# Swin block on one Trainium2 core: the first unit normalized ahead of the weights, tables on GpSimd, constants on two queues, two MLP units prepared in attention's drain

## The chip, the core and the metric

The kernel runs on one core of one Trainium2 chip. A core has TensorE (PE, matmuls, and PEld, its weight loads), VectorE (DVE), ScalarE (ACT), GpSimd (POOL) and SyncE (SP, which only issues transfers here), and 16 DMA engines that move data for all queues. The engines run their own instruction streams and wait for each other on semaphores. The metric is the device time of one execution in microseconds (us); lower is better.

## The reference

One Swin transformer block with shifted windows on x of shape (16, 56, 56, 48), fp32, 6 heads of 8 channels, windows of 7 by 7:

```python
xn = _ln(x, norm1_g, norm1_b)
xs = jnp.roll(xn, (-3, -3), axis=(1, 2))          # windows of 7x7 = 49 tokens
qkv = (xw @ qkv_w + qkv_b).reshape(-1, 49, 3, 6, 8).transpose(2, 0, 3, 1, 4)
attn = jnp.einsum('bhnd,bhmd->bhnm', q * SCALE, k) + rpb[None]      # relative position bias
attn = softmax(attn + MASK)                        # -100 between regions of the shifted image
out = einsum('bhnm,bhmd->bnhd', attn, v).reshape(-1, 49, 48) @ proj_w + proj_b
x1 = x + roll(window_reverse(out), (3, 3))
h = _ln(x1, norm2_g, norm2_b)
h = gelu(h @ fc1_w + fc1_b) @ fc2_w + fc2_b        # 48 -> 192 -> 48, exact gelu
return x1 + h
```

## The kernel before

The 1024 windows are worked in 64 units of 16 windows (784 tokens, laid as 112 partitions by 7 by 48). All 64 units of x and of the residual stay in SBUF (`xres`). fp32 precision is kept by splitting operands into a high and a low half in fp16 or bf16 and summing the products. There are two phases, each its own block, with a barrier of all engines between them.

**Attention phase.** Every engine's stream is written as `step(t, ...)`, called for t = -3 to 68 by `attention_phase`; a step holds work of several units at different depths: layer norm sums of unit t+3, normalization and transposes of unit t+2 (`ln_variance_scalar`, `ln_rsqrt`, `ln_scale`, `ln_high`, `ln_low`), projections of t+1, scores of t, softmax and value products of t-1 and t-2, output projection and residual of t-3, the second norm's centring, squares and sums of t-4 and t-5. So the order of instructions on an engine is fixed by hand, and a wait holds everything behind it on that engine.

Before the steps run the constants must be made. All transfers are issued by SP: x of unit 0, weights (97 rows of 736), shifts, gains and identity (counted by `s_const`), x of unit 1, bias and mask tables, w2 and b2 (counted by `s_tabs`), x of units 2 and 3. PE multiplies the norm's shifts into the weights (L559, L560). DVE then runs step(-3), `prepare_weights` (L899 to L931: scale, rearrange, split into `wh` and `wl`), step(-2), and `prepare_tables` (L939 to L946: four mask kinds plus bias in three fp16 tables `bs_h`, `bt_h`, `bt_l`, and w2's halves). POOL first clears `KAh`, `Qh` and `Vb` (L405 to L409), then takes its part of the first unit's norm. ACT evicts the first K projection (KM, L461) after the variance of unit 1 (L250), which needs DVE's sum of squares (L245).

**MLP phase.** Per unit POOL centres and scales x1 (`xc` L1017, `mxn` L1026), ACT and DVE make its two halves (L1051, L1141), SP issues a DMA transpose to `hT` (L1003), PE makes the hidden layer (L1072 to L1078), ACT the gelu (L1041), DVE its low half (`gl`, L1133), PE the second matmul (L1087 to L1097), DVE adds the residual (L1155), SP stores. The transpose is three units ahead of the matmuls. The second norm's rstd is a square root on ACT and one Newton step on DVE (`refine`, L208 to L211): for units 0 to 6 late in the attention phase, for units 7 to 63 in the MLP phase's step -1.

## Time and profile before

| | |
|---|---|
| time, median of 3 runs | 1015.25 us (1012.13 to 1016.6) |
| profiled execution | 1012.1 us, span 1010.3 us |
| mean granted PE clock | 0.986 of full speed |
| PE, DVE, ACT, POOL busy | 935.3, 897.6, 763.1, 782.2 us |

Attention runs from the start to 802 us, the MLP phase from there to the end; the profile cuts the span in 40 slices of 25 us, and there PE is busy for 1, 4 and 8 tenths of the first three slices, then 9 or more everywhere but around the change of phase (slices 31 to 33: 8, 4 and 8) and in the last (8). In a timeline row the first number is the start in us from the start of the span, the second how long it took, then engine, line, operation, the tile written and those read, partitions by elements; in brackets the idle time before it and what ended it. Rows that are alike and follow each other are merged (x2), their times with the gaps between them. "SPq" is SP issuing a transfer.

### The profile page before, as it was taken

What the parts mean: (1) busy time and instruction counts of PE and PEld (TensorE: products, weight loads), DVE (VectorE), ACT (ScalarE), POOL (GpSimd) and SP (SyncE); (2) the same over time, 40 slices, a digit from 0 to 9 for tenths busy, and PEclk for the clock granted to TensorE, in tenths of its full rate; (3) what the DMA queues carried; (4) which work ended last, traced back from release to release, by engine and by line L of the source; (5) the groups of instructions that cost most, each with busy time, mean ns of one, the idle gap of its engine ahead of it and who ended that gap; (6) DMA issues with size and microseconds to landing.
All of it is one profiled execution on the core that took longest, in us unless ns stands there. A gap on an engine that the chain in (4) does not pass through costs nothing. (4 is left out here: it accounts for less than half of the span.)

```text
span 1010.3 us, 45295 instructions
## 1 busy us (share of the span) xinstructions
PE 935.3 (93%) x16004; PEld 752.3 (74%) x16004; DVE 897.6 (89%) x2029; ACT 763.1 (76%) x1734; POOL 782.2 (77%) x971
## 2 busy tenths in 40 slices
PE   1489999999999999999999999999998489999998
PEld 0258888888888888888888888888887346666665
DVE  5668999999999999999999999999996599999997
ACT  0368888888888888888888888888886445555554
POOL 6348888888888888888888888888886667776772
PEclk9999999999999999999999999999999689999999
DMA  2023332222222222222222223222222045555554
GB/s 58 12 70 77 79 79 66 68 76 77 76 66 68 77 76 76 66 70 76 76 75 66 70 76 76 74 67 72 75 67 58 1 90 116 118 114 118 119 111 109
DMA packets 139237, 77.32 MB, mean 77 GB/s; under 512 B 105923, under 2 KB 138980, under 8 KB 139190
## 3 DMA queue, kind: packets, MB, share of 16 engines
q1 hardware_dynamic: 139190, 76.69, 30.9%
q8 instruction: 30, 0.49, 0.2%
q14 instruction: 17, 0.14, 0.0%
HBM read 10.48 MB, written 9.63 MB: 20 GB/s over the span
## 5 line engine op out<-in xcount | busy, mean ns | idle before, releaser
L415 POOL TENSOR_TENSOR pl<-p 113x294 f16<-113x294 f32 x512 | 347.8, 691 | 53.5 <-ACT p L486 42.5
L811 DVE TENSOR_REDUCE rowmax<-banks 113x12 f32<-113x588 f32 x256 | 192.4, 752 | 46.2 <-PE banks L634 45.9
L651 PE MATMUL banks<-Qh,KAg 128*128 128x147 f16 x2048 | 218.1, 228 | 0.0
L486 ACT ACTIVATE p<-banks 113x294 f32<-113x294 f32 x512 | 207.1, 418 | 11.6 <-PE banks L651 7.7
L651 PEld LDWEIGHTS banks<-Qh,KAg 128*128 128x128 f16 x2048 | 166.7, 97 | 31.2
L667 PE MATMUL banks<-Vb,p 113*128 113x36 f16 x3072 | 183.7, 180 | 0.9 <-POOL pl L415 0.9
L667 PE MATMUL banks<-Vb,pl 113*128 113x36 f16 x1536 | 169.2, 180 | 0.0
L667 PEld LDWEIGHTS banks<-Vb,p 113*128 113x128 bf16 x3072 | 161.9, 97 | 1.1 <-POOL pl L415 1.1
L1041 ACT ACTIVATE gel<-banks 128x448 f32<-128x448 f32 (+1 forms) x192 | 91.2, 511 | 88.0 <-PE banks L1073 86.5
L620 PE MATMUL banks<-bs_h,idt 113*128 113x294 f16 x512 | 146.6, 294 | 10.4 <-DVE rowmax L811 2.4
L620 PE MATMUL banks<-bt_h,idt 113*128 113x294 f16 x512 | 148.3, 290 | 2.5 <-DMA Qh<-mT 1.9
L634 PE MATMUL banks<-KAh,QAg 128*128 128x147 f16 x1024 | 148.6, 230 | 0.0
L620 PE MATMUL banks<-bt_l,idt 113*128 113x294 f16 x512 | 147.7, 288 | 0.0
L255 POOL TENSOR_TENSOR rstd<-var,mhalf 112x7 f32<-112x7 f32 x64 | 95.3, 1489 | 41.5 <-ACT var L250 41.0
L667 PEld LDWEIGHTS banks<-Vb,pl 113*128 113x128 f16 x1536 | 126.4, 96 | 0.0
L634 PEld LDWEIGHTS banks<-KAh,QAg 128*128 128x128 f16 x1024 | 101.0, 99 | 21.2 <-issue 0.4
L1133 DVE TENSOR_TENSOR gl<-gel 128x448 f16<-128x448 f32 (+1 forms) x192 | 112.8, 615 | 2.9 <-ACT gel L1041 2.8
L1026 POOL TENSOR_TENSOR mxn<-xc,refined 112x336 f32<-112x336 f32 x57 | 74.7, 1311 | 36.3 <-DVE htok L1141 27.4
L445 POOL TENSOR_TENSOR otok<-on,otok 113x384 f16<-113x384 f32 x64 | 59.9, 935 | 50.4 <-ACT otok L544 50.4
L568 PE MATMUL banks<-xT,wh 97*128 97x392 f16 x256 | 87.7, 343 | 8.0 <-DVE KA L784 6.9
L827 DVE TENSOR_TENSOR on<-banks,rsum 49x192 f32<-49x192 f32 x256 | 90.2, 352 | 3.9
L569 PE MATMUL banks<-xT,wl 97*128 97x392 f16 x256 | 87.1, 340 | 0.0
(150 smaller groups left out, 2688.4 us busy)
## 6 DMA issues: line engine op xcount, KB each, us to landing
Qh<-QAB SPq DMA_DIRECT2D x192, 98.0 KB, 2.2
Vb<-Vn SPq DMA_DIRECT2D x256, 54.0 KB, 2.1
xres<-in_x SPq DMA_DIRECT2D x64, 147.0 KB, 2.2
KAh<-KA SPq DMA_DIRECT2D x192, 49.0 KB, 1.9
out_y<-ybuf SPq DMA_DIRECT2D x64, 147.0 KB, 2.1
Qh<-mT SPq DMA_DIRECT2D x128, 4.6 KB, 2.2
hT<-htok SPq DMA_TRANSPOSE x48, 2.8
w<-in_weights SPq DMA_DIRECT2D x1, 278.9 KB
```

The costliest lines, as they stand in the source:

```text
L255: nc.gpsimd.tensor_tensor(rstd[:, :], var[:, :], mhalf[:, :], ALU.pow).then_inc(s_pow, 1)
L415: nc.gpsimd.tensor_tensor(pl[p % 4][:, :, :, 0:N].rearrange("p a w n -> p (a w) n"), p32[p % 4][:, :, :, 0:N].rearrange("p a w n -> p (a w ...
L486: nc.scalar.activation(p32[p % 4][:, :, :, 0:N].rearrange("p a w n -> p w a n"), src, ACT.Exp, scale=1.0 / SB).then_inc(s_exp, 1)
L568: nc.tensor.matmul(bank[:, 0:HALF], wh[:, col:col + FULL], tok, start=True, stop=False)
L620: nc.tensor.matmul(bank[:, 0:2 * COLS].rearrange("p (w n) -> p w n", w=2), idt[0:AP_, :], src, start=start, stop=False, skip_group_check=True)
L634: i = nc.tensor.matmul(bank[:, w * COLS:(w + 1) * COLS], QAg[upar][:, 2 * p + w, :, :].rearrange("p g n -> p (g n)"), KAh[upar][:, :, 2 * ...
L651: i = nc.tensor.matmul(bank[:, w * COLS:(w + 1) * COLS], KAg[upar][:, 2 * p + w, :, :].rearrange("p g n -> p (g n)"), Qh[upar][:, level, : ...
L667: i = nc.tensor.matmul(dst, pr[:, hp, :, :].rearrange("p w n -> p (w n)"), v, start=(k == 0), stop=(k == 2))
L811: nc.vector.tensor_reduce(rowmax[:, 2 * p:2 * p + 4, :].rearrange("p (k w) a -> p k (w a)", k=2), sc[0:AP_, :, 0:2 * COLS].rearrange("p k ...
L827: i = nc.vector.tensor_tensor(dst, o[:, :, :, 0:HD], rs.unsqueeze(3).to_broadcast([N, 4 * HP, G, HD]), ALU.mult)
L1041: nc.scalar.activation(gel[par][:, k, 0:cols], hb[:, 0:cols], ACT.Gelu, scale=1.0 / (SX * SWT)).then_inc(s_g, 1)
L1133: nc.vector.tensor_tensor(gl[par][:, k, 0:cols], gel[par][:, k, 0:cols], g_high(par)[:, k, 0:cols], ALU.subtract).then_inc(s_gl, 1)
```

## The change

- The first unit's norm is moved ahead: in `attention_phase` step(-2) now runs before the weights. DVE's early clears are cut in two functions and called inside step(-3) and step(-2), behind the sums.
- Constants on two queues: shift, gain and identity are issued by ACT, before its first activation. SP issues x of unit 0, the weights, x of unit 1, then the rest.
- The tables move from DVE to GpSimd: ACT scales mask and bias once, POOL makes the three tables in four instructions over all kinds. POOL clears `KAh` at first, `Qh[0]` and `Vb` later, and DVE clears `Qh[1]` in `prepare_weights`. In `prepare_weights` what K, Q and V need comes first and raises `s_prep` at once.
- `w32`, `wqkv`, `w2f`, bias and mask lie in the buffers that the MLP phase uses for `hT` and `htok`.
- The second norm's rstd is made in three parts, units 0 to 6 (early), 7 to 58 (middle), 59 to 63 (last): half variance and square root of the first 59 units at once in step 65, Newton for the early ones on DVE in the same step (before: step 66), the middle's products on POOL, the last's on DVE in MLP step 1.
- Two MLP units (FRONT = 2) are prepared in attention's steps 65 to 67: centring and scaling on POOL, halves on ACT and DVE, transposes by SP. The clears of `htok` move into step 64, those of `gel` and `gl` to POOL.

```diff
+LATE = UNITS - 5
+FRONT = 2
@@ attention_phase
             step(-3, 1, False)
+            step(-2, 0, False)
             if weights:
                 weights()
-            step(-2, 0, False)
             if tables:
                 tables()
@@ sync
             load(0, 0)
-            for dst, src in ((w32, weights), (shift, shifts), (gain, gains), (idt, ident)):
-                sp.dma_start(dst[:], src).then_inc(s_const, 16)
+            sp.dma_start(w32[:], weights).then_inc(s_const, 16)
             load(1, 1)
...
+                if isinstance(t, int) and UNITS + 2 <= t < UNITS + 2 + FRONT:
+                    u = t - UNITS - 2
+                    sp.wait_ge(s_mlo, done(u))
+                    mlp_transpose(sp, u)
@@ gpsimd
             for k in KAh:
-                nc.gpsimd.memset(k[:, :, :, :], 0.0)
-            for k in Qh:
-                nc.gpsimd.memset(k[:, :, :, :, :], 0.0)
-            for k in Vb:
-                i = nc.gpsimd.memset(k[:, :, :, :, :], 0.0)
+                i = nc.gpsimd.memset(k[:, :, :, :], 0.0)
             i.then_inc(s_vz, 1)
...
+                if isinstance(t, int) and t == UNITS + 1:
+                    for u in range(FRONT):
+                        mlp_centre(pool, u, u % 2)
                 if exists(t - 2):
                     ...
+                if isinstance(t, int) and t == UNITS + 1:
+                    pool.wait_ge(s_rstd2, 1)
+                    for u in range(FRONT):
+                        mlp_scale(pool, u, u % 2)
+            def prepare_tables():
+                nc.gpsimd.memset(Qh[0][:, :, :, :, :], 0.0).then_inc(s_vz, 1)
+                pool.wait_ge(s_scaled, 1)
+                bias = [rpb32[:, k:k + 1, :].to_broadcast([AP_, 4, COLS]) for k in range(2)]
+                nc.gpsimd.tensor_tensor(bs_h[:, :, :], mask32[:, :, :], bias[0], ALU.add)
+                link(nc.gpsimd.tensor_tensor(bt_h[:, :, :], mask32[:, :, :], bias[1], ALU.add))
+                link(nc.gpsimd.tensor_tensor(mask32[:, :, :], mask32[:, :, :], bias[1], ALU.add))
+                nc.gpsimd.tensor_tensor(bt_l[:, :, :], mask32[:, :, :], bt_h[:, :, :], ALU.subtract).then_inc(s_tables, 1)
+                for k in Vb:
+                    i = nc.gpsimd.memset(k[:, :, :, :, :], 0.0)
+                i.then_inc(s_vz, 1)
@@ scalar
+            for dst, src in ((shift, shifts), (gain, gains), (idt, ident)):
+                act.dma_start(dst[:], src).then_inc(s_const, 16)
...
+                if isinstance(t, int) and t == UNITS + 2:
+                    for u in range(FRONT):
+                        mlp_high(act, u, u)
             def tables():
+                act.wait_ge(s_tabs, NTABS)
+                nc.scalar.activation(mask32[:, :, :], mask32[:, :, :], ACT.Copy, scale=SB)
+                nc.scalar.activation(rpb32[:, :, :], rpb32[:, :, :], ACT.Copy, scale=SB).then_inc(s_scaled, 1)
                 act.wait_ge(s_prep, 1)
@@ vector
-                    nc.vector.tensor_scalar(var_e[:, :, :], sqsum2[:, 0:EARLY, :], 1.0 / C, EPS, ALU.mult, ALU.add).then_inc(s_var2, 1)
+                    dve.wait_ge(s_sqsum2, LATE)
+                    half_variance(slice(0, LATE)).then_inc(s_var2, 1)
...
-                if isinstance(t, int) and t == UNITS + 2:
+                if isinstance(t, int) and t == UNITS + 1:
                     dve.wait_ge(s_std2, 1)
-                    refine(link, ...)
+                    link(invert_deviation(early))
+                    link(square_times_variance(nc.vector, early, link))
+                    refined(early).then_inc(s_rstd2, 1)
+                if isinstance(t, int) and UNITS + 2 <= t < UNITS + 2 + FRONT:
+                    mlp_low(dve, t - UNITS - 2, t - UNITS - 2)
             def prepare_weights():
+                nc.vector.memset(Qh[1][:, :, :, :, :], 0.0).then_inc(s_vz, 1)
...
-            def prepare_tables():
-                dve.wait_ge(s_tabs, NTABS)
-                for k, (hi, lo) in enumerate(((bs_h, None), (bt_h, bt_l))):
-                    for a in range(4):
-                        ...
@@ MLP phase, vector
-            nc.vector.tensor_scalar(var2[:, :, :], sqsum2[:, EARLY:UNITS, :], 1.0 / C, EPS, ALU.mult, ALU.add).then_inc(s_var2, 1)
+            half_variance(last).then_inc(s_var2, 1)
+            invert_deviation(middle).then_inc(s_rstd2, 1)
...
-                if isinstance(t, int) and t == -1:
+                if isinstance(t, int) and t == 1:
                     dve.wait_ge(s_std2, 2)
-                    refine(link, var2[:, :, :], ...)
-                    clear_pads()
+                    link(invert_deviation(last))
+                    link(square_times_variance(nc.vector, last, link))
+                    refined(last).then_inc(s_rstd2, 1)
+                if isinstance(t, int) and t == 2:
+                    dve.wait_ge(s_newton_p, 2)
+                    refined(middle).then_inc(s_rstd2, 1)
```

On DVE at the start of the program, before (`w` is w32, the weights as loaded; names after "waits" are semaphores; rows between the pieces are left out):

```order
L900 TENSOR_TENSOR w<-w,banks 1x384 [waits preparation_chain]
L901 TENSOR_SCALAR w<-w,gain 96x304 [waits preparation_chain]
...
L245 TENSOR_REDUCE sqsum<-sq 112x7 [waits squared]
L225 TENSOR_REDUCE ssum<-xres 112x7 [waits mean_ready,x_loaded1]
L270 SCALAR_TENSOR_TENSOR xtok<-xn,xtok 112x7x48 [waits x_high_ready]
L939 TENSOR_TENSOR p_0<-mask,rpb 113x147 [waits tables_loaded]
L940 TENSOR_SCALAR bs_h<-p_0 113x147 [waits preparation_chain]
```

And now, at the same place (`hT_all` holds the weights and `wqkv`):

```order
L290 TENSOR_REDUCE sqsum<-sq 112x7 [waits squared]
...
L270 TENSOR_REDUCE ssum<-xres 112x7 [waits mean_ready,x_loaded1]
L315 SCALAR_TENSOR_TENSOR xtok<-xn,xtok 112x7x48 [waits x_high_ready]
L1002 MEMSET Qh 128x4704
L1003 MEMSET hT_all 97x256
L1004 MEMSET hT_all 1x2 [waits preparation_chain]
...
L1012 TENSOR_TENSOR hT_all<-hT_all,banks 1x304 [waits shift_products]
L1013 TENSOR_SCALAR hT_all<-hT_all,gain 96x304 [waits preparation_chain]
```

The sum of unit 1 (which waits for x of unit 1), the low half of unit 0 and a clear of 4704 elements now stand ahead of the weights; the tables are gone from DVE.

On POOL at the end of the attention phase, before (L442 centres units 61, 62 and 63; L445 is the low half of unit 63's attention output):

```order
L442 TENSOR_TENSOR xc<-xres,nmean 112x336 [waits residual_squared,residual_added]
L445 TENSOR_TENSOR otok<-on,otok 113x8x48 [waits o_high_ready]
L442 TENSOR_TENSOR xc<-xres,nmean 112x336 [waits residual_squared,residual_added] x2
L950 UNCONDITIONAL_BRANCH
L1010 UNCONDITIONAL_BRANCH [waits barrier_Pool_Activation_PE_DVE_SP_gather]
```

And now:

```order
L491 TENSOR_TENSOR xc<-xres,nmean 112x336 [waits residual_squared,residual_added]
L238 TENSOR_TENSOR xc<-xres,nmean 112x336 x2
L497 TENSOR_TENSOR otok<-on,otok 113x8x48 [waits o_high_ready]
L243 TENSOR_TENSOR xn<-xc,rstd 112x336 [waits mlp_centred,residual_rstd_ready]
L243 TENSOR_TENSOR sq<-xc,rstd 112x336 [waits mlp_centred]
L491 TENSOR_TENSOR xc<-xres,nmean 112x336 [waits residual_squared,residual_added] x2
L1045 UNCONDITIONAL_BRANCH
```

MLP units 0 and 1 are centred ahead of the last attention low half and scaled behind it, ahead of the last two centrings of the residual.

## Rows read from the trace of the kernel before

**Rows 1.** Two stretches: length, busy PE, PEld, DVE, ACT, POOL, PE clock, DMA

```profile
799.00:810.00 11.00, 0.00 (x0) 0.00 (x0) 7.87 (x21) 4.33 (x8) 7.97 (x10) 0.50 0.13 26
836.00:900.00 64.00, 63.43 (x1115) 40.12 (x1114) 63.89 (x107) 36.76 (x88) 44.99 (x44) 1.00 0.52 116
```

**Rows 2.** DMA, 13 to 15.5 us: packets, MB, share; x's second load: landing

```profile
q1 hardware_dynamic: 52, 0.06, 6.9%
...
xres<-in_x SPq DMA_DIRECT2D x1, 147.0 KB, 10.7
```

**Rows 3.** Timeline of PE and ACT in the start

```profile
15.55 1.32 PE L559 MATMUL banks<-w,shift 48*97 48x304 f32 x2 [15.55 <-DMA idt<-in_ident]
31.64 0.48 PE L568 MATMUL banks<-xT,wh 97*128 97x392 f16 x1 [1.02 <-ACT xT L538]
...
37.43 0.21 ACT L250 ACTIVATE var<-sqsum 112x7 f32<-112x7 f32 x1 [5.57 <-DVE sqsum L245]
37.55 0.57 ACT L461 ACTIVATE KM<-banks,lorow 128x392 f16<-128x392 f32 x1
40.79 0.47 ACT L266 ACTIVATE xtok<-xn 112x336 f16<-112x336 f32 x1
```

**Rows 4.** Timeline of DVE in the start

```profile
1.03 0.91 DVE L756 MEMSET QAg<- 128x1024 uint32 x1 [1.03 <-PEq L1263]
18.27 0.48 DVE L899 TENSOR_TENSOR w<-w,banks 1x304 f32<-1x304 f32 x1 [7.89 <-PE banks L560]
25.50 0.45 DVE L245 TENSOR_REDUCE sqsum<-sq 112x7 f32<-112x336 f32 x1
29.20 0.53 DVE L270 SCALAR_TENSOR_TENSOR xtok<-xn,xtok 112x336 f16<-112x336 f32 x1 [2.85 <-ACT xtok L266]
29.65 0.30 DVE L939 TENSOR_TENSOR p<-mask,rpb 113x147 f32<-113x147 f32 x1
36.60 0.31 DVE L946 SCALAR_TENSOR_TENSOR w2l<-w2f,w2h 128x144 f16<-128x144 f32 x1
36.82 0.49 DVE L245 TENSOR_REDUCE sqsum<-sq 112x7 f32<-112x336 f32 x1
```

**Rows 5.** Timeline of POOL in the start

```profile
4.89 7.98 POOL L407 MEMSET Qh<- 128x4704 f16 x2
12.81 3.02 POOL L409 MEMSET Vb<- 128x1728 f16 x2
26.33 1.50 POOL L255 TENSOR_TENSOR rstd<-var,mhalf 112x7 f32<-112x7 f32 x1 [9.71 <-ACT var L250]
```

**Rows 6.** POOL's `mxn` in the MLP phase, 840 to 1000 us

```profile
L1026 POOL TENSOR_TENSOR mxn<-xc,refined x51: 1285/1292/1413, 841.1 to 991.3; 112x336 f32<-112x336 f32 x51
```

**Rows 7.** Timeline of all engines in the drain

```profile
794.96 0.91 POOL L445 TENSOR_TENSOR otok<-on,otok 113x384 f16<-113x384 f32 x1 [1.49 <-ACT otok L544]
798.24 0.75 POOL L442 TENSOR_TENSOR xc<-xres,nmean 112x336 f32<-112x336 f32 x1 [2.37 <-ACT sq L504]
...
799.08 0.46 DVE L208 RECIPROCAL rstd_e<-std_e 112x49 f32<-112x49 f32 x1
```

**Rows 8.** Timeline of all engines in the MLP phase's first steps

```profile
807.00 1.33 SPq L1003 DMA_TRANSPOSE hT<-xtok  x1
...
806.01 0.97 DVE L1141 SCALAR_TENSOR_TENSOR xtok<-mxn,xtok 112x336 f16<-112x336 f32 x1 [0.72 <-ACT xtok L1051]
...
809.67 2.64 DVE L208 RECIPROCAL rstd<-std 112x399 f32<-112x399 f32 x1
812.34 0.81 DVE L209 TENSOR_TENSOR square<-rstd 112x399 f32<-112x399 f32 x1
...
814.84 0.56 DVE L1133 TENSOR_TENSOR gl<-gel 128x448 f16<-128x448 f32 x1
...
810.09 0.56 PE L1072 MATMUL banks<-hT,wh 97*128 97x448 f16 x1 [11.54 <-DMA hT<-xtok]
816.92 0.30 PE L1087 MATMUL banks<-b2r,ones 1*128 1x336 f16 x1 [1.88 <-DVE gl L1133]
```

More of the change, by code:

```diff
@@ L106, in swin_block_kernel @@
         sqsum2 = sb("sqsum2", [PT, UNITS, CH], f32)
-        var_e, std_e, rstd_e, square_e, refined_e = (sb(name, [PT, EARLY, CH], f32) for name in
-                                                     ("var_e", "std_e", "rstd_e", "square_e", "refined_e"))
+        rstd2 = sb("rstd2", [PT, UNITS, CH], f32)
+        early, middle, last = slice(0, EARLY), slice(EARLY, LATE), slice(LATE, UNITS)
         xc = [sb(f"xc{i}", [PT, CH, C], f32) for i in range(2)]
@@ new lines, in deviation, with invert_deviation, square_times_variance @@
+        def deviation(part):
+            return nc.scalar.activation(rstd2[:, part, :], sqsum2[:, part, :], ACT.Sqrt, scale=-2.0)
+        def invert_deviation(part):
+            return nc.vector.reciprocal(rstd2[:, part, :], rstd2[:, part, :])
+        def square_times_variance(engine, part, link):
+            link(engine.tensor_tensor(nmean[:, part, :], rstd2[:, part, :], rstd2[:, part, :], ALU.mult))
+            return engine.tensor_tensor(nmean[:, part, :], nmean[:, part, :], sqsum2[:, part, :], ALU.mult)
@@ new lines, in refined, with mlp_centre, mlp_scale @@
+        def refined(part):
+            return nc.vector.scalar_tensor_tensor(rstd2[:, part, :], nmean[:, part, :], 1.5, rstd2[:, part, :],
+                                                  ALU.add, ALU.mult)
+        def mlp_centre(pool, u, par):
+            wait(pool, s_mxn, done(u - 2))
+            nc.gpsimd.tensor_tensor(xc[par][:, :, :], x_of(u), spread(of_unit(nmean2, u)), ALU.add).then_inc(s_mxc, 1)
+        def mlp_scale(pool, u, par):
+            pool.wait_ge(s_mxc, done(u))
+            wait(pool, s_mlo, done(u - 2))
+            nc.gpsimd.tensor_tensor(mxn[par][:, :, :], xc[par][:, :, :], spread(of_unit(rstd2, u)),
+                                    ALU.mult).then_inc(s_mxn, 1)
@@ L958, in swin_block_kernel, with fresh @@
         ybuf = [sb(f"ybuf{i}", [PT, CH * C], f32) for i in range(2)]
-        mxn = [sb(f"mxn{i}", [PT, CH, C], f32) for i in range(2)]
-        var2, std2, rstd2, square2, refined2 = (sb(name, [PT, UNITS - EARLY, CH], f32) for name in
-                                                ("var2", "std2", "rstd2", "square2", "refined2"))
-        def refined_of(u):
-            if isinstance(u, int) and u < EARLY:
-                return of_unit(refined_e, u)
-            return of_unit(refined2, u - EARLY)
+        def fresh(u):
+            return exists(u) and not (isinstance(u, int) and u < FRONT)
         def g_high(par):
@@ L1013, in step, with pool_link @@
                 par = slot % 2
-                if exists(t + 5):
-                    u = t + 5
-                    wait(pool, s_mxn, done(u - 2))
-                    nc.gpsimd.tensor_tensor(xc[1 - par][:, :, :], x_of(u), spread(of_unit(nmean2, u)), ALU.add).then_inc(s_mxc, 1)
-                if exists(t + 4):
-                    u = t + 4
-                    if not isinstance(u, int) or u == EARLY:
-                        pool.wait_ge(s_rstd2, 2)
-                    elif u == 0:
-                        pool.wait_ge(s_rstd2, 1)
-                    pool.wait_ge(s_mxc, done(u))
-                    wait(pool, s_mlo, done(u - 2))
-                    nc.gpsimd.tensor_tensor(mxn[par][:, :, :], xc[par][:, :, :], spread(refined_of(u)),
-                                            ALU.mult).then_inc(s_mxn, 1)
+                if fresh(t + 5):
+                    mlp_centre(pool, t + 5, 1 - par)
+                if isinstance(t, int) and t == 0:
+                    pool.wait_ge(s_rstd2, 2)
+                    square_times_variance(nc.gpsimd, middle, pool_link).then_inc(s_newton_p, 1)
+                if fresh(t + 4):
+                    if not isinstance(t, int):
+                        pool.wait_ge(s_rstd2, 4)
+                    mlp_scale(pool, t + 4, par)
+            def pool_link(i):
+                i.then_inc(s_newton_p, 1)
+                pool.wait_ge(s_newton_p, 1)
+            for k in (*gel, *gl):
+                nc.gpsimd.memset(k[:, :, HTOK:GW], 0.0)
+                i = nc.gpsimd.memset(k[:, 1, 3 * PT:HTOK], 0.0)
+            i.then_inc(s_pads, 1)
             mlp_phase(pool, step)
```

181 lines of the change are left out of this document (95 added, 86 removed).

## The prediction, made before the changed kernel had run

> **What bounds the kernel now.** I read the page's slices first, for where PE is not busy: 1, 4 and 8 tenths in the first three, 8, 4, 8 around 800 us, 9 elsewhere. The change puts nothing new in the loops of either phase, so only these two places can move. In the MLP phase the busy time by stretches shows DVE at 63.89 of 64 us [rows 1]: from 836 us on, DVE is the bound beside PE, and a gain at 800 us reaches the end only as far as DVE's own work ends earlier. Between 799 and 810 us PE does nothing and its granted clock is 0.50, the lower of its two levels (1.2 GHz).
>
> **The start, before.** Then the timelines, one engine at a time. PE's first products wait until 15.55 us for the constants [rows 3]. The reader is to see why: from 13 to 15.5 us the hardware queue's packets fill 6.9% of 16 engines, about one engine of sixteen, and x of unit 1, 147 KB issued at 5.0 us, lands 10.7 us later, at 15.7 [rows 2]. The weights (97 rows) travel on one engine, and whatever has a share there waits behind them. DVE prepares the weights from 18.27 to 25.50, takes the sums, closes unit 0's halves at 29.73 (29.20 and 0.53), then builds the tables from 29.65 to 36.91; only then comes the sum of squares of unit 1 at 36.82, and ACT, whose stream has the variance of unit 1 ahead of it, evicts the first K at 37.55 [rows 3, 4]. PE had started that K at 31.64. So the first eviction is set by DVE's order, and everything after it is the ramp.
>
> **Constants on two queues: nothing.** The weights keep their place behind x of unit 0, so PE's products still end near 18.27. The identity landed at 15.55 and the weights cannot be more than some tenths before it. The Trainium skill ("DMA: Bandwidth & Descriptors", section on issuing engines not being separate queues) says that DMAs started by several engines run on the same 16 engines and only issue time is saved; by that rule this edit is worth nothing, and the one busy engine agrees. The same page (why a semaphore rises by 16) lets a transfer use the largest number up to 16 that divides its partitions, which for 97 is one.
>
> **Normalization ahead of the weights.** Unit 0's first half of the norm is easily done by 11 us. But DVE's stream now has the sum of unit 1 ahead of unit 0's low half. I place it at the landing of x of unit 1, 15.6 (it still waits behind the weights). Sum 0.5, mean on ACT 0.2, high half on ACT 0.47, low half 0.53 [rows 3, 4]: 17.4, against 29.73. That is early enough to be off the path: PE's products end at 18.27 anyway.
>
> **Clear of Qh[1] on DVE.** It stands behind that low half. Clearing 1024 words took 0.91, 0.89 ns each [rows 4]; 4704 elements come to 4.2 us; POOL took 3.99 for the same shape [rows 5]. Low end: if DVE clears two fp16 at a time, 2.1; high end 4.2 plus a tenth. I take 4.2, the nearest rows, so DVE comes to the weights at 21.6 instead of 18.27: 3.3 us given back. The Trainium skill ("VectorE: DVE Perf Modes", zero memsets as uint32) says one cycle per element whatever the type; at its 0.96 GHz that is an estimated 4.9 us, and the sum would be 0.7 us worse by it.
>
> **Weights without tables.** The weights' work is the same, 18.27 to 25.50, 7.2 us, now with w2's halves (0.31 for the second, some 0.5 both) in it: 21.6 + 7.2 + 0.5 = 29.3 for the sum of squares of unit 1, in place of 36.82. The first eviction follows 0.73 later, at 30.1 instead of 37.55: **7.5 us earlier**. The first K needs only the first part of the weights and is ready before that.
>
> **Tables on POOL.** POOL clears Qh[0] (3.99) from about 17.3. ACT's scaling waits for unit 0's xT: before, 1.9 us from the low half's end (29.73) to PE's first K (31.64); now from 18.27, so 20.2. Then squares 0.47 and two scalings, at 0.47 for 336 elements 0.8 for 588 and 0.4 for 294: 21.9. Four additions of 588 at POOL's 0.75 per 336 [rows 7] are 1.3 each, 5.3: 27.2. Vb's clears 3.0 [rows 5]: 30.2. POOL's rstd of unit 1 can start then; var is ready at 29.9. 1.50 and 0.75 later, 32.5, ACT may take unit 1's high half, which in ACT's order comes 3.24 after the eviction (40.79 less 37.55), 33.3. So there are 0.8 us of cover. In the MLP phase POOL's 0.75 operation takes 1.29 beside a busy DVE [rows 6]; if the additions swell so, 3.8 us more, 3.0 past the cover. Bounds 0 and 3.0; DVE's work at 21.6 to 29.3 is small instructions with gaps, so I take 1.0. **Start: 7.5 - 1.0 = 6.5 us** (4.5 to 9.6, with the fast clear).
>
> **The drain, up to the phases' boundary.** The two centrings of MLP units 0 and 1 fall on POOL where it idled 1.49 us before L445 at 794.96 [rows 7]: 1.5 us of work in 1.49, nothing. The wait for rstd added on POOL has behind it the two scalings and the last centrings of the residual; the Newton steps (four instructions, 1.6 us) start on DVE at about 795, done 796.6, the scalings end at 798.1, and the centring of unit 62 was at 798.24 after 2.37 idle. Nothing again. On DVE Newton's leaving of 799.08 makes room for the low halves of units 0 and 1, about 799.7 and 800.7. SP issues the second transpose until about 802.4 (1.33 for one [rows 8]), and the barrier needs SP too: the MLP block starts at 802.6 as before.
>
> **The MLP's first steps.** Unit 0's transpose is issued at 799.8 instead of 807.00; PE started 3.1 us after the issue (810.09), so 802.9. ACT's first gelu is behind unit 2's high half: POOL's pads 0.8 (an estimate), two centrings and a scaling 2.3, from 802.6: 805.7, ACT 0.47. DVE's reciprocal (2.64 for 399, 2.4 for 364) is under that; unit 2's low half ends at 807.0. The first `gl` starts at 807.0 instead of 814.84, and PE's second matmul, 2.1 us after it before (816.92), at 809.6 with unit 3's low half between: 7.3 us earlier. Of this DVE gives back in steps 1 and 2 the last part's Newton, four small instructions, 1.3, and the middle's last step, 0.6 (0.81 for a pass over 399). **MLP: 7.3 - 1.9 = 5.4 us.** The other count, DVE's work that leaves the phase, since DVE is the bound: two low halves 1.9 (0.97 each), clears and b2 1.7, pads 0.6, two products on 399 elements some 1.4, less the last part's launches 0.5: 5.1. Bounds: 2.5, if the pads, centrings and both products on POOL (0.8 each) swell by 1.72 and hold the low halves back, and 7.3, if nothing is given back.
>
> **Sum.** 6.5 + 5.4 = 11.9. The profiled execution took 1012.1 us (span 1010.3, 1.8 around it), so 1000.2 by its own measure. It is at the fast end of the three runs, median 1015.25, which are 0.4% apart; the same 11.9 from the median gives 1003.3. I say **1002.5 us**.
>
> **Rivals.**
> A. POOL becomes the bound of the start, 3.0 us past its cover as worked out, and a like swelling in the first MLP steps takes 2.5. For it: 1.29 against 0.75 in rows 6. Against: that is beside a DVE at 99.8%, and the centring in the drain took 0.75 [rows 7]. Gain 4.5 + 2.9 = 7.4: 1007. The Trainium skill ("GPSIMD Engine Reference", key points) says that GpSimd shares its SBUF interfaces with VectorE; by that rule the tables beside DVE's scaling are slowed, and rows 6 agree with it for the MLP phase.
> B. The change doesn't carry: the early start of PE runs at the low clock (0.50 in rows 1), DVE gives everything back at the barrier since SP's second transpose holds it to its landing (3 us), and the start is A's. Gain 4.5 + 0.5 = 5: 1010.
> C. Slower: POOL's additions with a repeated operand run as its power does, 1.50 for 49 elements [rows 5], 31 ns each, and not at 2.2. The cover of the start (7.5 us and 0.8) is used up when the four take 13.6 us, 3.4 each; with the drain's 5.4 and 5 us of bound, slower decides from about 6 us each. At 7 us each 14.4 are lost, 5.4 gained: 1024. Against: every addition of 336 here takes 0.75, with a spread operand too.
>
> **How the numbers follow.** Forecast 0.67, A 0.17, B 0.12, C 0.04. The measurement can tell about 0.5% (5 us) from no change: below 1010.2 is faster. Faster: 0.67 + 0.17, and a little of B for the runs' scatter, less as much of the others, 0.85; same 0.11; slower 0.04. The range: 9.6 + 7.3 from 1015.25 is 998, and the base itself may be 2 to 3 us lower, 996; up to B, 1010.
>
> **What would show it.** In the changed profile: PE's first products at about 15.5; DVE's low half of unit 0 at 17, then a clear of about 4 us before L1012 at about 21.6; the first KM at 30; on POOL four additions of 1.3 and rstd of unit 1 at 30; in the drain the first transpose 7 us before PE's old start, the barrier where it was, PE idle some 4.5 us in place of 11.5, the first `gl` 4 us after the barrier instead of 12. Wrong if weights land elsewhere, if additions take over 2 us, or if DVE's share from 836 us on is another.

## The result, and the profile after

The changed kernel takes 1009.89 us (median of 17 runs, 1005.8 to 1012.6), the kernel before in the same session 1013.37: ratio 0.9963, 95% interval 0.9952 to 0.9975, so 3.7 us faster by the ratio and 3.5 by the medians. (One of the 17 executions of the kernel before took 2220.3 us, which no profile here explains; it hardly moves the median.) Forecast were 1002.5 us and a gain of 11.9. The direction was right, the size was three times too large. The kernel before had also been put at 1015.25 us from three runs, 1.9 us above its median here. The profiled execution has a span of 1007.4 us against 1010.3.

How far each stage is ahead of the kernel before, in the two profiled executions (start times of the same instruction, changed minus before, so a lead stands as a negative number; the changed kernel was profiled a second time later on):

```
                                        forecast    first     second profile
first eviction KM (before: 37.55 us)      -7.5      -2.08       -2.32
residual written, unit 8 (183.65)                   -1.39       -1.07
residual written, unit 58 (756.98)        -6.5      -0.22       -1.15
residual written, unit 63 (798.67)                  -0.72       -1.65
POOL's first work behind the barrier (802.54)  0    -0.33       -1.27
output copy of unit 0 (819.17)                      -2.01       -3.60
output copies, unit 6 on, to the end     -11.9      -2.87       -3.08
```

So the first eviction gained 2.1 us and not 7.5, and the MLP's first steps some 2 and not 5.4. The timeline of DVE in the start of the changed kernel shows where 4.85 us of the forecast gain went:

```profile
15.62 0.50 DVE L270 TENSOR_REDUCE ssum<-xres 112x7 f32<-112x336 f32 x1 [3.98 <-DMA xres<-in_x]
16.77 0.79 DVE L315 SCALAR_TENSOR_TENSOR xtok<-xn,xtok 112x336 f16<-112x336 f32 x1 [0.65 <-ACT xtok L311]
18.49 3.98 DVE L1002 MEMSET Qh<- 128x4704 f16 x1 [0.93 <-issue]
...
23.53 0.48 DVE L1012 TENSOR_TENSOR hT_all<-hT_all,banks 1x304 f32<-1x304 f32 x1
24.05 1.25 DVE L1013 TENSOR_SCALAR hT_all<-hT_all,gain 96x304 f32<-96x304 f32 x1
25.33 4.20 DVE L1014 TENSOR_SCALAR hT_all<-hT_all 97x128 f32<-97x128 f32 x1
29.56 1.03 DVE L1019 COPY hT_all<-hT_all 97x16 f32<-97x16 f32 x12
...
34.74 0.50 DVE L290 TENSOR_REDUCE sqsum<-sq 112x7 f32<-112x336 f32 x1
```

The low half of unit 0 and the length of the clear are as forecast, the weights begin at 23.53 instead of 21.6 (these rows answer to [rows 4]). But the two scalings, which took 0.37 and 0.23 us in the kernel before, took 1.25 and 4.20. The same stretch on POOL (against [rows 5]):

```profile
17.14 4.02 POOL L512 MEMSET Qh<- 128x4704 f16 x1
21.11 1.32 POOL L515 TENSOR_TENSOR bs_h<-htok_all,hT_all 113x588 f16<-113x588 f32 x1
22.39 1.32 POOL L516 TENSOR_TENSOR bt_h<-htok_all,hT_all 113x588 f16<-113x588 f32 x1
23.80 1.32 POOL L517 TENSOR_TENSOR htok_all<-htok_all,hT_all 113x588 f32<-113x588 f32 x1
25.20 1.30 POOL L518 TENSOR_TENSOR bt_l<-htok_all,bt_h 113x588 f16<-113x588 f32 x1
26.43 3.01 POOL L520 MEMSET Vb<- 128x1728 f16 x2
35.71 1.50 POOL L300 TENSOR_TENSOR rstd<-var,mhalf 112x7 f32<-112x7 f32 x1 [6.27 <-ACT var L295]
```

POOL's additions take the 1.3 us that were forecast. L1013 ends at 25.30, just behind POOL's change from one addition to the next (25.12 to 25.20); L1014 passes over POOL's changes at 26.5 and 27.9 and ends at 29.53, when POOL's last clear is over at 29.44. ACT then evicts the first K (against [rows 3]):

```profile
35.36 0.21 ACT L295 ACTIVATE var<-sqsum 112x7 f32<-112x7 f32 x1 [14.57 <-DVE sqsum L290]
35.47 0.57 ACT L536 ACTIVATE KM<-banks,lorow 128x392 f16<-128x392 f32 x1
```

The first steps of the MLP phase, POOL and then DVE (against [rows 8]):

```profile
802.21 0.14 POOL L1114 MEMSET gel<- 128x48 f32 x1 [2.52 <-POOLq L1045]
...
806.26 1.55 POOL L243 TENSOR_TENSOR sq<-xc,rstd 112x336 f32<-112x336 f32 x1
807.89 0.75 POOL L238 TENSOR_TENSOR xc<-xres,nmean 112x336 f32<-112x336 f32 x1
808.60 2.55 POOL L229 TENSOR_TENSOR nmean<-rstd 112x364 f32<-112x364 f32 x1
811.23 0.96 POOL L230 TENSOR_TENSOR nmean<-nmean,sqsum 112x364 f32<-112x364 f32 x1
812.14 0.75 POOL L243 TENSOR_TENSOR xn<-xc,rstd 112x336 f32<-112x336 f32 x1
```

```profile
806.59 0.61 DVE L1208 TENSOR_TENSOR gl<-gel 128x448 f16<-128x448 f32 x1
...
813.50 0.58 DVE L252 SCALAR_TENSOR_TENSOR xtok<-xn,xtok 112x336 f16<-112x336 f32 x1 [3.01 <-ACT xtok L248]
...
817.16 0.49 DVE L1230 SCALAR_TENSOR_TENSOR ybuf<-banks,xres 112x336 f32<-112x336 f32 x1
```

And PE at the start of unit 0's second layer:

```profile
810.11 0.43 PE L1175 MATMUL banks<-b2r,ones 1*128 1x336 f16 x1 [2.48 <-DVE gl L1208]
```

The first `gl` comes at 806.59, forecast 807.0, and PE's second matmul at 810.11, forecast 809.6: the preparation does what it says. Then unit 4's scaling on POOL (812.14) stands behind the two products, 3.5 us, and DVE waits 3.01 us for it. Unit 0's output copy stands behind that wait in DVE's order and comes at 817.16, seven us behind the second matmul.

### The profile page after: what moved, and what is told of

It is laid out like the page before. It is cut to its first block and busy times, and to the rows that moved or that the text cites. A ratio compares the mean times of both kernels' runs of the same rounds, so it can differ in the third digit from the quotient of the medians.

```text
span 1007.4 us, 45258 instructions
## 1 busy us (share of the span) xinstructions
PE 938.5 (93%) x16004; PEld 754.1 (75%) x16004; DVE 899.8 (89%) x2004; ACT 765.1 (76%) x1736; POOL 788.0 (78%) x984
## 3 DMA queue, kind: packets, MB, share of 16 engines
q1 hardware_dynamic: 138870, 76.62, 31.5%
## 5 line engine op out<-in xcount | busy, mean ns | idle before, releaser
L536 ACT ACTIVATE KM<-banks,lorow 128x392 f16<-128x392 f32 x128 | 75.0, 586 | 11.1 <-PE banks L650 9.9
```

## The experiments

The edits are given in short form, not as full code. The letters of theories are those of the texts written ahead of each run; they are not the prediction's rivals A to C, and A and B change a little from run to run.

**First four: who holds the scalings.** Theory A: POOL's streaming. Theory B: their place in memory, or the clear ahead of them.

`e1_vb_early`: two clears of POOL moved out of the stretch.

```
+ for k in Vb: clear            # behind POOL's first clears
  adds of the tables
- for k in Vb: clear
```

> POOL's two clears of Vb (3.01 us, at 26.43 in the changed kernel) are issued right behind its first clears instead of behind the four table adds; nothing else differs. Theory A (VectorE's two f32 scalings, L1013 and L1014, get through only while POOL pauses): POOL is busy with clear and adds until about 26.5 instead of 29.4, so the second scaling ends near 26.6 instead of 29.5, and the first eviction KM starts at 32.5 instead of 35.47, 3 us earlier. Theory B (the two scalings are slow by their own buffer, which now lies in the transposes' tile, or by a wait that the trace does not show): they still take 1.25 and 4.20 us and KM stays at 35.5. In neither does VectorE reach them at another time (24.05).

Measured:

```profile
24.03 1.25 DVE L1013 TENSOR_SCALAR hT_all<-hT_all,gain 96x304 f32<-96x304 f32 x1
25.30 1.25 DVE L1014 TENSOR_SCALAR hT_all<-hT_all 97x128 f32<-97x128 f32 x1
```

The second scaling ends at 26.55, with POOL's last addition (26.47); KM starts at 32.49, as A says. One run: 1004.8 us. The 2.98 us are still there in the loop: unit 8's residual is 4.80 us ahead of the kernel before instead of 1.39.

`e2_qh1_pool`: four us taken from DVE and given to POOL.

```
- dve: clear Qh[1]              # ahead of the weights
+ pool: clear Qh[1]             # behind the clears of Vb
```

> The clear of Qh[1] (3.98 us on VectorE) goes to POOL, behind its clears of Vb; VectorE has 4 us less to do ahead of the weights. Theory A (the scalings wait for a pause of POOL): VectorE reaches the scalings at about 20, and the second one ends only when POOL does, near 33.4 (29.4 and 4.0 of the added clear), unless it fits a pause: KM at about 39, 3.5 us LATER than the changed kernel's 35.47, with less work on VectorE. Theory B (the clear on VectorE is what cost the gain, the scalings being slow by themselves): KM at 31.5, 4 us earlier.

Measured, DVE and then POOL:

```profile
19.00 2.19 DVE L1013 TENSOR_SCALAR hT_all<-hT_all,gain 96x304 f32<-96x304 f32 x1
21.22 1.23 DVE L1014 TENSOR_SCALAR hT_all<-hT_all 97x128 f32<-97x128 f32 x1
22.48 7.06 DVE L1019 COPY hT_all<-hT_all 97x16 f32<-97x16 f32 x12
26.68 2.86 DVE L1023 COPY hT_all<-hT_all 97x24 f32<-97x24 f32 x2
29.59 4.08 DVE L1026 TENSOR_SCALAR wh<-hT_all 97x304 f16<-97x304 f32 x1
```

```profile
26.45 3.01 POOL L520 MEMSET Vb<- 128x1728 f16 x2
29.40 4.09 POOL L522 MEMSET Qh<- 128x4704 f16 x1
```

DVE has 4 us less to do and KM comes 2.6 us later than in the changed kernel, at 38.03 (A: about 39; B: 31.5). A cast of 304 elements, 0.32 us in the changed kernel, takes 4.08, from the start of POOL's clear to its end. The scalings did get through at POOL's changes of instruction (21.0 and 22.3); what waits is whatever stands next on DVE. Of the twelve copies (1.03 us in the changed kernel, 7.06 here) two are held by an addition each and let three more pass behind them; the last four are held to the end of the clears at 29.5.

`e3_scale_tt`: the scalings in another form.

```
- tensor_scalar(w, w, gain)     ; tensor_scalar(w, w, HD ** -0.5)
+ tensor_tensor(w, w, gain spread) ; tensor_tensor(w, w, root spread)
```

> The two scalings of the weights become TENSOR_TENSOR with the factor as a broadcast column, over the same bytes at the same place, POOL's work untouched. Theory A (it is the form TENSOR_SCALAR on f32 that waits for POOL; L1012, a TENSOR_TENSOR, passed beside POOL's add in 0.48): they take about 0.5 and 0.25 us, and the copies and casts behind them begin at 24.9. These have run only with POOL idle so far: if COPY and the f32 cast pass as well, KM starts at 30.8; if they wait in their turn, the chain resumes at 29.4 and KM stays at 35.3. Theory B (the buffer or a hidden wait): the two still take 5 us together.

Measured:

```profile
23.22 0.48 DVE L1014 TENSOR_TENSOR hT_all<-hT_all,banks 1x304 f32<-1x304 f32 x1
23.73 1.40 DVE L1015 TENSOR_TENSOR hT_all<-hT_all,gain 96x304 f32<-96x304 f32 x1
25.17 1.27 DVE L1017 TENSOR_TENSOR hT_all<-hT_all,root 97x128 f32<-97x128 f32 x1
26.48 3.23 DVE L1023 COPY hT_all<-hT_all 97x16 f32<-97x16 f32 x12
```

A's claim on the form falls: these wait too, and behind them the copies, to 29.7; KM 34.58. The one TENSOR_TENSOR that passes beside an addition in 0.48 has an input in PSUM; those that wait have both inputs in SBUF.

`e4_qh1_early`: DVE's clear in its own idle time.

```
+ dve: clear Qh[1]              # end of the other clears, before unit 1's sum
- dve: clear Qh[1]              # ahead of the weights
```

> The clear of Qh[1] stays on VectorE but is issued at the end of its other clears, into the 3.98 us in which it waited for x of unit 1. Theory A (POOL holds the scalings): VectorE reaches them near 20, while POOL clears Qh[0] (17.1 to 21.1) and then adds without a pause; the second scaling ends near 29.4 as before, and KM stays within 0.5 us of 35.47: four us of work taken off the path for nothing. Theory B (VectorE's clear is what cost the gain): KM at 31.5.

Measured: scalings at 19.92 (2.18) and 22.14 (1.23), copies 5.60 instead of 1.03, KM at 35.02. Four us taken off DVE's path give 0.45: A.

After these the mechanism reads: beside a POOL that works without a pause, DVE's scalings, casts and copies (and a TENSOR_TENSOR with both inputs in SBUF, beside the additions) end only just behind a change of POOL's instruction, and not every change lets one through. It does not hold for all of DVE's work in SBUF: its clears and reductions ran at full speed there, and so did a TENSOR_SCALAR of one element per partition (0.15 us at 23.11, in the midst of an addition). The Trainium skill ("SBUF — State Buffer", section on two separate sides) states the contention as a lock: VectorE in a two-port mode, or with two SBUF inputs against a GpSimd operation that reads SBUF, and GpSimd share one pair of ports, held for a whole instruction while the other blocks fully. The traces agree (4.08 us for a cast of 0.32, POOL at 4.09 for a clear of 4.02).

**The best start.** `e5_clears_early`: Vb's and Qh[0]'s clears on POOL and Qh[1]'s on DVE, all ahead of unit 1. `e5b_adds_late`: the same, and one line more.

```
  pool.wait_ge(s_scaled, 1)
+ pool.wait_ge(s_prep, 2)       # e5b: the adds behind DVE's weights
```

> All the late clears go into the idle time ahead of unit 1: Vb and Qh[0] on POOL, Qh[1] on VectorE; no work is added or left out, and only the four table adds are left beside the weights. The four runs before have changed theory A: between two instructions of a busy POOL exactly one waiting VectorE instruction gets through (scaling or copy, TENSOR_SCALAR, TENSOR_TENSOR or COPY alike, 32-bit in SBUF), and the rest when POOL stops. Theory A: VectorE reaches the scalings at 20.0 with POOL idle, does both in 0.4 and 0.25 and some of the copies, until the adds start at 21.4; the rest waits for their end at 26.7, so KM starts near 32.1, 3.4 earlier than the changed kernel's 35.47, about as with the clears of Vb alone moved (32.49). Theory B (each clear taken off the path gives its own time): KM at 28.5.

> As the run before (clears early), and POOL's four adds wait until VectorE is done with the weights (PE needs the tables only for the first scores). Theory A (POOL's streaming is all that slows the weights): scalings 0.37 and 0.23, twelve copies 1.03, all as in the kernel before; the weights are done at 26 and KM starts at 26.7, 8.8 us earlier than the changed kernel. The adds then run 26.0 to 31.3, ahead of unit 1's rstd (from 31.3 instead of 35.7), so that 4 us of it should be left in the span. Theory B (VectorE's weights are slower now by their place in memory): the copies and scalings stay long and KM is later than 28.

Measured, the weights on DVE in e5b:

```profile
22.02 0.37 DVE L1015 TENSOR_SCALAR hT_all<-hT_all,gain 96x304 f32<-96x304 f32 x1
22.43 0.23 DVE L1016 TENSOR_SCALAR hT_all<-hT_all 97x128 f32<-97x128 f32 x1
22.69 1.03 DVE L1021 COPY hT_all<-hT_all 97x16 f32<-97x16 f32 x12
```

With POOL still, all durations are those of the kernel before, in the same memory: B is out. I had missed that the clears now delay unit 0 and the sum of unit 1 by 2.9 us (18.55), so KM is at 31.78 in e5 and 28.60 in e5b, 2 us later than expected in the latter. Unit 8's residual is 5.50 and 5.48 us ahead: the 3.2 us between the two evictions are worth nothing. In e5b the adds stand ahead of unit 1's rstd on POOL (33.45 against 32.02), but that 1.4 us does not reach the loop either: unit 3's rstd is at 52.60 in e5b and 52.63 in e5. One run each: 1005.4 and 1004.3 us.

`e8_order_back`: the start's order undone, unit 0's low half behind the weights.

```
- step(-2); weights(); tables()
+ weights(); step(-2); tables()
```

> The start's order is undone: VectorE's clears first, then the weights, then unit 0's low half; tables stay on POOL, constants on two queues, the drain as changed. Theory A (32-bit work of VectorE waits for POOL's streaming): with POOL waiting for unit 1's sum, which now stands behind the weights, the scalings run in 0.37 and 0.23; KM starts near 30, 5 us earlier than the changed kernel's. But POOL's Qh[0] clear and the adds are then behind unit 1's centring and end at 37, and unit 1's rstd stands behind them, near 37 instead of 35.7: the first residual write is at the kernel before's 91.6 (-1.0 to +1.5), since rstd of unit 1 has set it in every run so far (at 32.0, 32.7, 35.7 and 38.3 it came 5.6, 4.7, 1.7 and -0.1 us earlier than before). Ratio near 0.998. Theory G (the first eviction sets the start): the residual write comes 5 us earlier than the changed kernel's, ratio near 0.992.

Measured: 1014.17 us, ratio 1.0009 (0.9997 to 1.0021). The scalings take 0.37 and 0.23, KM starts at 31.73, and the first residual is 1.9 us later than before: theory G falls. On POOL:

```profile
37.56 3.01 POOL L520 MEMSET Vb<- 128x1728 f16 x2
40.54 1.50 POOL L300 TENSOR_TENSOR rstd<-var,mhalf 112x7 f32<-112x7 f32 x1
```

I had left out Vb's clears in the expectation; rstd is 2.7 us later than in the kernel before (37.81) and the loop 2.0. Over the runs, rstd of unit 1 and unit 8's residual against the kernel before: e8 +2.7/+2.0, e2 +0.5/+0.3, changed -2.1/-1.4, e3 -3.0/-2.4, e1 -5.1/-4.8, e5 -5.8/-5.5; but e5b -4.4/-5.5, and with the same start in later runs -4.4/-5.3 (e12) and -4.4/-3.6 (e9). So e8 rules the first eviction out as the measure (KM 5.8 us earlier than before, the loop 2.0 later). Unit 1's normalization goes with the loop's phase to 1.3 us in all profiles; that it sets the phase is not shown. Without the new order, and with POOL's tables and clears then ahead of unit 1's rstd, the changed kernel is no faster than the one before, so the gain needs the order; 1.4 us of it are there in the loop, the rest comes behind it.

`e13_one_queue`: the three constants back on SP's queue.

> The changed kernel with the three constants back on SP's queue behind the weights, ahead of x of unit 1. If the split over two queues is worth nothing (as predicted): PE's first products start at 15.3 to 15.9, unit 1's sum on VectorE at 15.6 to 16.5, the first eviction KM within 0.5 us of 35.47. If it is worth the three issues (some 1.3 to 2 us): x of unit 1 lands that much later, and everything up to KM moves with it, 36.8 or later.

Measured: PE's first products 15.79 (15.25 in the changed kernel), unit 1's sum 15.96 (15.62), KM 35.81 (35.47). By this one profile the split is worth 0.5 us at PE and 0.3 us at the sum and the eviction. (This execution lost 2 us at unit 55, as the changed kernel's first profile lost 1.2, so its time, 1012.7, tells nothing of the edit.)

**The MLP's first steps.** `e6_middle_dve`: POOL's products and the last refinement of the middle units to DVE, right behind its reciprocal.

```
  link(invert_deviation(middle))                       # DVE
+ link(square_times_variance(nc.vector, middle, link))
+ refined(middle)
- t == 0: square_times_variance(nc.gpsimd, middle)     # POOL
- t == 2: refined(middle)
```

> MLP alone: the two products over the 52 middle units (2.55 and 0.96 us on POOL) and their last refinement go to VectorE, right behind its reciprocal of 2.42 us, where VectorE waits 1.26 us. Theory C (POOL's products stand ahead of unit 4's and 5's normalization and cost the ramp 3 us): unit 4 is scaled on POOL at about 808.6 instead of 812.1, VectorE no longer waits 3.0 us for it, and the first output copies come 2 to 3 us earlier than the changed kernel's 817.2 and 820.1; ratio to the kernel before near 0.9937. Theory D (what paces the first MLP units is VectorE's own work or PE at its low clock): the same 2 us of work appear on VectorE, the third unit's low half starts later, and the output copies move by less than 0.7 us; ratio as the changed kernel's, 0.9963.

Measured: 1006.7 us, ratio 0.9937 (0.9913 to 0.9961). POOL scales unit 4 at 805.90, 6.8 us behind its first work of the phase instead of 9.9, and DVE doesn't wait. The steady output copies are 6.17 us ahead of the kernel before, but 3.80 of these are there at the last residual already (1.8 of it from a step in the drain that has nothing to do with the edit, see the end); in the changed kernel it is 2.87 and 0.72. So the phase itself gained 2.4 against 2.1, and the ratio's gain can't be put down to the edit by this run alone. What rows show is the wait gone and the first output copy 13.7 us behind POOL's first work of the phase, against 14.3 to 15.0 in the profiles with the changed kernel's MLP phase.

`e7_front0`: `FRONT = 2` becomes 0.

> The changed kernel without the two units prepared ahead (all of them are prepared behind the barrier); its start, its refinement in three parts and its memory stay. Theory C: the first gl comes some 8 us later than 806.6 less what the split refinement still gives, the first output copy 5 to 7 us later; the ratio to the kernel before is near 1.003 (start's gain of 1.4 us kept, ramp as before or a little worse). Theory D (the preparation buys little since the ramp is paced elsewhere): the output copies move by under 2 us and the ratio stays at 0.998 or below.

Measured: 1008.8 us, ratio 0.9961 (0.9943 to 0.9979), the changed kernel's own: without the preparation nothing is lost that the times can tell, which is to some 2 us. The phase alone: 0.4 us gained between the last residual and the steady copies, against 2.15 and 1.4 in the changed kernel's two profiles. But the barrier is 3.1 us behind the last residual instead of 4.3 (before: 3.9): SP's two transposes hold it for 1.2 us. D's size is right. Unit 4's low half stands behind POOL's two products here too (1.18 and 2.58 us) and is at 813.16, there 813.50; but POOL's first work of the phase is at 798.81 here and 802.21 there, so behind it the preparation did save 3.1 us, against the 1.2 that it cost at the barrier.

`e10_pe_fed`: the granted clock.

```
+ 36 matmuls of 128 columns behind PE's last attention work
+ 20 matmuls of 128 columns in front of each of the first waits for gl
```

> The changed kernel with matmuls on PE whose results nothing reads: 36 of 128 columns behind its last attention work, where it idles 4.4 us before the barrier, and 20 in each of the first waits for gl. Theory H (the first MLP units are paced by PE's granted clock, 0.50 from 795 to 813 and 1.00 only from 822, in the kernel before and the changed one alike; with PE busy it rises earlier): granted clock 1.00 from about 806 on, the third and fourth output copies 2 to 3 us earlier than the changed kernel's 823.6 and 826.7, ratio 0.993 to 0.994. Theory C (the wait is for POOL's products and VectorE): the clock rises, and the copies stay within 0.7 us (or later, where a filler matmul stands ahead of a ready one); ratio 0.996 to 0.997.

Measured, stretches of 3 us (length, busy PE, PEld, DVE, ACT, POOL, PE clock, DMA share, GB/s):

```profile
804.00:807.00 3.00, 3.00 (x23) 2.27 (x22) 1.84 (x4) 1.58 (x5) 2.92 (x4) 0.54 0.34 67
807.00:810.00 3.00, 2.38 (x54) 1.68 (x51) 1.38 (x3) 0.42 (x1) 2.92 (x2) 1.00 0.34 67
810.00:813.00 3.00, 1.97 (x26) 1.49 (x23) 1.54 (x4) 2.02 (x5) 2.84 (x5) 1.00 0.00 0
813.00:816.00 3.00, 0.82 (x19) 0.55 (x20) 2.97 (x6) 0.93 (x3) 2.45 (x3) 1.00 0.00 0
816.00:819.00 3.00, 3.00 (x40) 1.58 (x36) 3.00 (x7) 1.26 (x3) 1.38 (x2) 0.67 0.76 125
819.00:822.00 3.00, 3.00 (x47) 2.08 (x47) 2.25 (x5) 0.54 (x1) 2.11 (x3) 0.50 0.59 117
```

The clock stood at 1.00 from 807 to 816, and the first two output copies were 0.6 and 1.5 us further ahead than the last residual, where the changed kernel's were 1.3 and 2.2. The first copy stands 14.95 us behind POOL's first work of the phase in both, at a clock of 0.50 for most of the way there and at 1.00 from 807 to 816 here: it does not wait for the clock (C). Then PE idled, the clock fell to 0.50 for the next units, and the lead melted to 0.05. Ratio 0.9954 (0.9935 to 0.9973), not to be told from the changed kernel's. H falls for the first units. For the units behind them it does not: in this run and in e5 (0.50 from 813 to 819, 7.31 us ahead at the last residual, 6.65 in the steady copies) a late stretch at the low clock goes with a lost lead, and the next part has this for all profiles.

**What differs by itself.** `c1_again`: the changed kernel, unedited.

> The changed kernel itself, unedited, profiled a second time. Its first profile lost 1.2 us of its lead where it left the loop (unit 55) and did not gain 1.6 to 1.8 us at unit 61 that four of the eight kernels run since did, three of them with nothing changed in attention's body. If that belongs to the execution (theory E), this profile has one or both otherwise: residual writes of units 55 to 63 earlier by 1 to 3 us than in the first profile, the barrier near 799 instead of 802.2. If it belongs to the program (theory F), the writes repeat the first profile's within 0.7 us. Ratio 0.9963 in either.

Measured: 1010.73 us, ratio 0.9971 (0.9951 to 0.9990). The loss of 1.2 us at unit 55 is absent, so that belongs to the execution (E); the gain at unit 61 is absent too, and the barrier is 0.9 us earlier, not 3. A shift of 1 to 2 us in one profile is therefore no evidence, except inside a stretch where rows show the mechanism.

Much of this spread goes with PE's clock in the MLP phase's first steps. Ten profiles have the changed kernel's MLP phase unedited. Sorted by when the clock was back at 1.00 for good (us behind POOL's first work of the phase, in stretches of 0.5 us), with what they gained between the last residual and the steady copies:

```
clock back at    gained          profiles
19.5             1.8 to 2.2      changed (first), e1, e3
23.0 to 23.5     0.6 to 1.4      changed (second), e4, e5b
24.5 to 25.5    -0.7 to 0.0      e2, e5, e8, e13
```

That is a spread of 2.8 us in one program, as large as the effects looked for. For the edited phases the pairs are e6 19.5 and 2.4, e9 14.0 and 4.3, e7 17.0 and 0.4, e12 14.5 and 1.0. No run held the clock up to the end of this stretch, so what of it is cause is not shown.

**Both mends.** `e9_both` is e5b with e6; `e12_both_front0` is e9 with `FRONT = 0`.

> The best start so far (all clears early, the adds behind the weights) with the middle refinement on VectorE. If the two add: residual writes 5.5 us earlier than the kernel before through the loop, output copies 7.8 us earlier or a little more, ratio 0.992 (1005 us), against 0.9963 of the changed kernel.

> The kernel with both mends (clears early and adds behind the weights; middle refinement on VectorE) without the two units prepared ahead. Theory C (preparing ahead is worth its ramp of some 2 us once POOL's products no longer stand in front of unit 4): the ratio to the kernel before is 0.9925 or higher, against 0.9904 with the preparation; the first output copy comes 4 us or more after its time with the preparation, the steady ones 2 us. Theory J (the two transposes that SP issues in the drain hold the barrier back by what the ramp gains: 1.2 us were seen): the barrier comes 1.2 us earlier, the steady copies move by less than 1 us, and the ratio is 0.990 to 0.9915.

Measured: e9 1004.21 us (five runs, 1002.4 to 1005.1), ratio **0.9904** (0.9888 to 0.9921), 9.0 us under the kernel before, with its whole interval below the changed kernel's. (It is the lowest median, but e5b's single run, 1004.3, is not to be told from it.) e12: 1007.45 us, 0.9946 (0.9927 to 0.9966). In the phase itself, from the last residual to the steady copies, e9 gains 4.3 us and e12 1.0. These two differ in the preparation alone, and their clocks came back at nearly the same time (14.0 and 14.5): so the preparation is worth 3 to 4 us (C: 3.3 in the phase, 3.2 by the medians, 4.2 by the ratios) once POOL's products no longer stand in front of unit 4. In the changed kernel, against e7, the times show none of it. e9's gain over e6 in the phase, 4.3 against 2.4, is between two identical phases and goes with the clock. DVE and POOL in e9:

```profile
797.67 2.42 DVE L226 RECIPROCAL rstd<-rstd 112x364 f32<-112x364 f32 x1
800.12 1.10 DVE L229 TENSOR_TENSOR nmean<-rstd 112x364 f32<-112x364 f32 x1
801.26 0.97 DVE L230 TENSOR_TENSOR nmean<-nmean,sqsum 112x364 f32<-112x364 f32 x1
802.26 0.97 DVE L233 SCALAR_TENSOR_TENSOR rstd<-nmean,rstd 112x364 f32<-112x364 f32 x1
...
807.12 1.05 DVE L252 SCALAR_TENSOR_TENSOR xtok<-xn,xtok 112x336 f16<-112x336 f32 x1
...
811.25 0.49 DVE L1228 SCALAR_TENSOR_TENSOR ybuf<-banks,xres 112x336 f32<-112x336 f32 x1
```

```profile
804.35 1.00 POOL L243 TENSOR_TENSOR xn<-xc,rstd 112x336 f32<-112x336 f32 x1 [0.51 <-DVE htok_all L252]
```

Unit 4's low half starts 9.6 us behind DVE's first work of the phase (797.57), in the changed kernel 11.3 (802.25 to 813.50), and the first output copy 13.7 instead of 14.9.

## Why the prediction was wrong, step by step

- **Constants on two queues, 0:** near (0.3 at the eviction by e13).
- **Low half of unit 0 at 17.4:** right; it ended at 17.56. **Clear of Qh[1] 4.2:** right, 3.98, and the estimate of 4.9 worked out from the Trainium skill ("VectorE: DVE Perf Modes", zero memsets) was too high; but DVE started it only at 18.49, 0.93 behind the low half, and reached L1012 at 23.53 instead of 21.6. I had also left wqkv's clears and the reductions of the identity (1.0 us) out of what now stands between.
- **Weights, "the work is the same, 7.2":** the step that failed. From 23.53 to the sum of squares at 34.74 it is 11.2 us, with w2's halves, where 7.7 were forecast and 1.0 of these had moved ahead, so 4.5 too much; the two scalings held by POOL took 5.45 instead of 0.60. I had seen the contention and priced it on POOL ("if the additions swell so", 0 to 3.0, taken 1.0), where there is none (1.3 each); the price on DVE, which is the path, stood in no term. Rival A had the same fault. The Trainium skill ("GPSIMD Engine Reference", key points) was cited there for the slowing of POOL; the question which of the two engines waits decided the case.
- **First eviction as the measure of the start:** wrong in kind too. e5b had it 3.2 us ahead of e5's with no gain, e8 3.7 us ahead of the changed kernel's with a loss of 3.4 in the loop.
- **Start, 6.5:** measured 2.1 and 2.3 at the eviction and 1.4 and 1.1 in the loop (1.1 to 2.2 over the five profiles with this start).
- **Drain, 0:** near. The barrier was held by SP's second transpose (1.2 us by e7 and the rows of the barrier); the forecast had that transpose end at 802.4 and the barrier unmoved.
- **First `gl` at 807.0:** right (806.59). **PE's second matmul at 809.6:** near (810.11). **Given back 1.9:** wrong. Put at nothing were POOL's two products (said as 0.8 each, measured 2.55 and 0.96) as a delay of unit 4, 3.0 us of waiting on DVE, and the last part's Newton took 2.2 and not 1.3. The lower bound of 2.5 named this case ("if ... both products on POOL swell by 1.72 and hold the low halves back"), and the 2.1 and 1.4 measured lie just under it, by the delay it names: one product swelled by more, the centrings hardly.
- **Range and chances:** 1010 as the upper end just held the 1009.9; rival B (gain of 5, 1010) was closest in size, for reasons of its own that were mostly not the ones at work; that the range held the time is luck.

Open: why e9's and e5b's identical starts ran 3.6 and 5.5 us ahead in the loop (they agree up to unit 2's rstd at 41.59 and part before unit 3's, 53.15 and 52.60), what sets the loop's phase, why some executions lose 1.2 to 2 us where they leave the loop at unit 55, and what makes PE's clock fall in the drain of some and not of others and return early or late in the MLP phase.

## What to carry to other kernels

Before giving POOL work beside DVE, list DVE's instructions of that stretch whose operands all lie in SBUF, and add to DVE's path the time from each to POOL's next change of instruction, or to POOL's next pause, since some waited over several changes; an idle gap of POOL is the place for its clears, and work that nothing needs soon belongs behind DVE's critical stretch. Find what the loop's phase follows by moving it, not by taking the first late instruction. Where one product stands ahead of the next unit on an in-order engine, the preparation in front of it may not show at all (0.9963 with it, 0.9961 without), and does once the product is moved (0.9904 and 0.9946).

## What the runs showed of the hardware

- POOL loses almost nothing to DVE in the start (1.32 to 1.44 for an addition of 588, 4.02 to 4.09 for a clear), while a DVE cast of 0.32 us takes 4.08. In the MLP phase both pay: POOL's two products took 2.55 and 0.96 in the changed kernel, 1.18 and 2.58 in e7, and DVE's low half 1.05 at 807.12 in e9, 0.50 at other places.
- DVE's MEMSET (3.98 us for 4704 fp16) and TENSOR_REDUCE (0.20, 0.34) ran at full speed beside POOL's clear and additions; so did operations with an input in PSUM (0.48).
- A step of the lead in the drain goes with PE's granted clock. Of fifteen profiles nine gained 1.5 to 1.8 us between the residuals of units 59 and 61, and these nine are those with a clock of 1.00 from 780 to 786 us, where the kernel before has 0.81; the other six, at 0.72 to 0.97, gained 0.24 at most. The stretch in the changed kernel's first profile and in e6's, with the same attention program:

```profile
780.00:786.00 6.00, 4.12 (x66) 3.59 (x64) 3.83 (x16) 2.07 (x6) 3.52 (x6) 0.83 0.01 1
```

```profile
780.00:786.00 6.00, 5.55 (x114) 5.05 (x115) 3.52 (x14) 3.06 (x7) 4.70 (x8) 1.00 0.01 3
```
